# Four kept chunks of exponentials with an order of steps of their own, and the first unit's query loads issued ahead of the wait for the last keys' store

## The chip, the cores and the metric

One Trainium2 chip, all 8 of its cores: two dies of four. Each core runs the same program on its own data (two sequences of 1024 tokens, four cores to a sequence; a core redoes the shared work of its sequence and writes 32 of the 128 output columns). The metric is the device time of the slowest core in microseconds (us), as the median of several executions. The engines of a core are PE (TensorE, with its weight loads PEld), DVE (VectorE), ACT (ScalarE), POOL (GpSimd) and SP (SyncE, which here issues every DMA). Each runs its own instructions in order, and they meet at semaphores.

## The reference

Three layers on x (2 x 1024 x 128), each added to x behind a layer norm. The first and the third are the same feed-forward layer with a router: 127 of the tokens of a sequence are chosen, go through attention among themselves and an MLP, and are scattered back. The middle one, where the change lies, is causal attention with 16 heads of 8 columns:

```
q = rope(x @ Wq.T + bq); k = rope(x @ Wk.T + bk); v = x @ Wv.T + bv
scores = q @ k.T / sqrt(8), -inf above the diagonal
out = softmax(scores) @ v;  out @ Wo.T + bo
```

## The kernel before

The order of the whole is: first feed-forward layer (to about 52 us of the profile), projections of queries and keys (to about 68 us), the attention itself (about 74 to 197 us), second feed-forward layer on the core's own columns (to the end).

**Queries and keys in three parts.** A rotated query or key is written as a sum of three bf16 parts (high, middle, low), so that bf16 matmuls give the scores at nearly f32 precision. ACT and POOL or DVE make the parts into one on-chip tensor, `parts_cmp`. `store_part` (L409 to L418) stores them to a scratch tensor in device memory, six stores for each half h of the tokens (three parts, queries and keys), and SP loads them back in the layout that the matmuls want: `load_keys` (three loads for a half and a group of four heads) and `load_queries` (three loads for a unit). In between, SP waits until all six stores of the half have landed (L425, L426), because the loads read what the stores wrote. SP then loads the first two units behind the stores of half 0, and the third behind those of half 1. `cmp`, the comparison masks of the feed-forward layers, lies in the same memory as `parts_cmp`.

**Units.** Attention is cut into eight units, `UNITS`: a half of the queries (512 rows) by a group of four heads. Half 0 sees 512 keys (short units: 0, 1, 6, 7), half 1 sees 1024 (long units: 2 to 5). A unit has these steps, each with a letter in the string `STEPS`:

- `t` tile (16 in a unit): PE multiplies 128 queries of one head by all keys that they may see, and DVE takes the row maximum (L861). Four PSUM banks hold tiles. A tile of a long unit takes two banks, so PE may be two tiles ahead of DVE there, and four in a short one.
- `x` split: POOL splits the 16 maxima of a unit into three bf16 parts. `m` max: PE transposes them, ACT copies them out (`shift`, L1039), and SP writes them by a DMA (L433) into extra rows of the queries, so that the next matmuls subtract them. The first `s` of the unit waits for that DMA.
- `s` score chunk (144 in all): PE computes 512 columns of transposed scores into one of three banks, and ACT takes the exponential into a kept buffer, `p_buf` (L1028). `k` hide: POOL zeroes what lies above the diagonal (L586).
- `p` values (72): PE multiplies 256 columns of kept exponentials of four heads by the values, in f32, as four column groups of the array (L1384). When the last `p` of a unit is done, ACT copies the sums out (L1045), and `z`, a PE transpose (L1398), lets DVE divide them.
- `w` warm: PE multiplies constants, to stay busy. `T`, `J`, `n`: turn, output projection and the next norm for half 1 of the tokens.

**The order.** `STEPS` was written out ahead of time, and `attention_plan` turns it into a list. Every engine walks through this list and does its own part of each step, so that the string is the order of PE's work, and DVE's, ACT's and POOL's work follows it. `BANKS` says which PSUM bank each `s`, `m` and `z` takes. Three chunks of exponentials are kept (`CHUNKS_KEPT`): chunk e goes to buffer e modulo 3, ACT may write it only when the values steps of chunk e - 3 are done (`prob_free`), and a `p` waits for the exponentials of its chunk or for POOL's zeroing.

Of the kernel before, what the change touches and what calls it, by code (L numbers as in the profile page):

```python
# [52 lines left out]
CHUNKS = [[[(0, 0, 512)], [(1, 128, 384), (3, 384, 128)], [(2, 256, 256)]],  # L53
          [[(kb, 512, 512)] for kb in range(5)] + [[(5, 640, 384), (7, 896, 128)], [(6, 768, 256)]]]

CHUNKS_KEPT = 3

ORDER = [(u, c) for u, (h, _) in enumerate(UNITS) for c in range(len(CHUNKS[h]))]

# [36 lines left out]
def tile_banks():  # L96
# [26 lines left out]


STEPS = (
    "ttttttwtwttwtwtwttwtwtwttwtwtwtxtwwwwmttttwtwtwttwtwtwsssttsstxssktstsspkmttkpttptpstsstsstpktssptstpkttppxtst"
    "mstwwtkptzsstsssttsspststsstspppstsststsstspptsxststksstmppkppppststsstksstspstsstpptsstsstsppssttssstsppppxts"
    "ststksstzmtksspppkpptsststssstsppststssstspptsststsstsppttstxsstkttststzmttpkppppsttttsssttksppttxstsstztsttst"
    "ststsppppssttststtstsppmxssssssppkmsssppskssszkpppskssszsppskssTksppssssspkJsspkpkpnppzz")
BANKS = (  # L130
    "01201201201201201201201201021021021021021021021021021021021021021021021021021010210210210210210210210210212012"
    "01201201201201201342013420134201304213204132041320")


def attention_plan():
# [37 lines left out]
def build(nc, x_d, masks_d, pos_d, rw_d, rb_d, fqkv_d, fwo_d, fw1_d, fw2_d, ln1_d, ln2_d,  # L173
# [5 lines left out]
    with ctx:  # L179
# [113 lines left out]
        o_rec = sc[:, 0:G]  # L293
        rq, rt = (shared[:, 2 * T * i:2 * T * (i + 1)].rearrange("p (w t) -> p w t", w=2) for i in range(2))
        xnt = shared[:, 4 * T:5 * T]
        p_buf = shared[:].rearrange("p (c j q) -> p c j q", c=3, j=HG)


        qk_scr = nc.dram_tensor("qk_parts", (2, 2, G, HD, PARTS, HG, TH), bf16, kind="Internal").ap()
# [32 lines left out]
        hi_ready, rem_q_ready, rem_k_ready, mid_ready, low_q_ready, low_k_ready = (  # L332
            sem("hi_ready"), sem("rem_q_ready"), sem("rem_k_ready"), sem("mid_ready"), sem("low_q_ready"), sem("low_k_ready"))
        v_ps, v_ready = sem("v_ps"), sem("v_ready")
        stored_parts = [[sem(f"stored_parts{w}{h}") for h in range(2)] for w in range(2)]
        keys_loaded = [[sem(f"keys_loaded{h}{g}") for g in range(G)] for h in range(2)]
        queries_loaded = [sem(f"queries_loaded{u}") for u in range(len(UNITS))]
        shift_loaded = [sem(f"shift_loaded{u}") for u in range(len(UNITS))]
# [27 lines left out]
        @block.sync  # L366
        def _(sp):
            def load(done, *pairs):
                for dst, src in pairs:
                    sp.dma_start(dst, src).then_inc(done, 16)  # L370

            for h in (1, 0):
                load(loaded_x[h], (half(xa, h), half(x_d, h)))
            load(loaded_r, (rw[:], rw_d.partition_broadcast(128)), (rb[:], rb_d.partition_broadcast(128)))
            load(loaded_p, (invf[:], invf_d.partition_broadcast(128)), (pos_i[:], pos_d))
            load(loaded_m, (masks[:], masks_d))
            load(loaded_f, (ln1[:], ln1_d), (ln2[:], ln2_d), (fqkv[:], fqkv_d), (fwo[:], fwo_d), (fw1[:], fw1_d), (fw2[:], fw2_d))
            load(loaded_a, (bv[:], bv_d.unsqueeze(0)), (bo[:], bo_d.partition_broadcast(128)),
                 (wqk[:], wqk_d), (bqk[:], bqk_d), (wv[:], wv_d), (wo[:], wo_d), (rope_c[:], rope_d))


            sp.wait_ge(minus_ready, 1)
            sp.dma_start(k_set[STACK:ROWS].rearrange("p g h j t -> p (g h j) t"),
                         minus_ones[STACK:ROWS].unsqueeze(1).to_broadcast([PARTS, G * 2 * HG, TH])).then_inc(minus_loaded, 16)

            def load_keys(n, g):

                for a in range(PARTS):
                    sp.dma_start(k_set[HD * PARTS * a:HD * PARTS * (a + 1), g, n].rearrange("p j t -> p (j t)"),
                                 qk_scr[1, n, g].rearrange("d p j t -> (d p) (j t)")).then_inc(keys_loaded[n][g], 16)  # L390

            def load_queries(u, a):

                h, g = UNITS[u]
                src = qk_scr[0, h, g, :, a].rearrange("d j t -> d (j t)")
                sp.dma_start(q_set[HD * PARTS * a:HD * PARTS * (a + 1), g, h].rearrange("p j t -> p (j t)"),
                             src.unsqueeze(1).to_broadcast([HD, PARTS, HG * TH])).then_inc(queries_loaded[u], 16)

            def load_unit(u):

                h, g = UNITS[u]
                for n in range(h + 1):
                    if (n, g) not in keys_sent:
                        keys_sent.append((n, g))
                        load_keys(n, g)
                for a in range(PARTS):
                    load_queries(u, a)

            keys_sent = []  # L409

            def store_part(h, which, p):
                cols = slice(TH * h, TH * h + TH)
                if p == 2:
                    sp.wait_ge((low_q_ready, low_k_ready)[which], h + 1)
                else:
                    sp.wait_ge((hi_ready, mid_ready)[p], 2 * h + which + 1)
                sp.dma_start(qk_scr[which, h, :, :, p].rearrange("g d j t -> (g d) j t"),
                             parts[:, which, p, cols]).then_inc(stored_parts[which][h], 16)  # L418


            for h in range(2):
                for p in range(PARTS):
                    for which in range(2):
                        store_part(h, which, p)
                for which in range(2):  # L425
                    sp.wait_ge(stored_parts[which][h], 16 * PARTS)  # L426
                for u in (range(FIRST_LONG), range(FIRST_LONG, AHEAD))[h]:
                    load_unit(u)


            for u, (h, g) in enumerate(UNITS):
                sp.wait_ge(st_taken, TAKEN_BEFORE["max", u, 0] + 1)
                sp.dma_start(q_set[STACK:ROWS, g, h].rearrange("p j (i c) -> p (j i) c", c=128),  # L433
                             shift[:, u % 2, :]).then_inc(shift_loaded[u], 16)
                if u + AHEAD < len(UNITS):
                    load_unit(u + AHEAD)

            sp.wait_ge(y_ready, 5)
            sp.dma_start(out_d, result[:]).then_inc(stored, 16)
            sp.wait_ge(stored, 16)  # L440

        @block.gpsimd
        def _(gp):
# [137 lines left out]
            def hide_later(e):  # L581

                gp.wait_ge(st_taken, TAKEN_WITH[e])
                for at in diagonals(e):
                    v = p_buf[:, e % CHUNKS_KEPT, :, at:at + 128]
                    last = P.affine_select(out=v, in_=v, compare_op=ALU.is_ge, fill=0.0, base=0,  # L586
                                           pattern=[[0, HG], [1, 128]], channel_multiplier=-1)
                last.then_inc(diag_done, 1)
# [314 lines left out]
        def _(ac):  # L903
# [117 lines left out]
            def exps(e, m):  # L1021
                n = HEADS_AT_ONCE[e]
                x = TAKEN_BEFORE["st", e, m]
                ac.wait_ge(st_ps, x + 1)
                if m == 0 and e >= CHUNKS_KEPT:

                    ac.wait_ge(prob_free, e - CHUNKS_KEPT + 1)
                A.activation(p_buf[:, e % CHUNKS_KEPT, n * m:n * m + n, 0:512 // n], bank(BANK_OF["st", e, m][0]).rearrange("p (j q) -> p j q", j=n),  # L1028
                             ACT.Exp, scale=SCALE).then_inc(st_taken, 1)

            def minus_max(u):
# [32 lines left out]
        def _(pe):  # L1064
# [301 lines left out]
            def values(e, n):  # L1366
# [12 lines left out]
                for kb, q0, w in CHUNKS[h][c]:  # L1379
                    lo, hi = max(at, PIECE * n), min(at + w, PIECE * (n + 1))  # L1380
                    if lo < hi:
                        q = q0 - TH * h + lo - at
                        for j in range(HG):
                            last = M.matmul(psum[VW * j:VW * j + VW, OUTPUT_BANK, q:q + hi - lo], v_set[:, kb, HG * g + j],  # L1384
                                            p_buf[:, e % CHUNKS_KEPT, j, lo:hi], start=(c == 0 and n == 0),
                                            stop=(c == len(CHUNKS[h]) - 1))
                    at += w
                if n + 1 == len(pieces(e)):
# [117 lines left out]
```

## Time and profile before

| | us |
|---|---|
| median of 3 runs (241.96 to 243.52) | 242.55 |
| the profiled execution, device time | 242.1 |
| its span on the slowest core, core 6 | 240.4 |
| spans of the 8 cores | 238.2 to 240.4 |
| busy on core 6: PE, DVE, ACT, POOL | 215.7, 177.6, 128.3, 68.5 |

The span goes from a core's first instruction to its last. Times within it are counted from the span's start on that core. A row of a timeline gives the start, how long the merged instructions took, the engine (SPq is the queue of SP's DMA issues), the line, the operation, the tiles written and read, and how many instructions the row holds; in square brackets stands the idle time just before, with what ended it. A busy PE is not a PE at its peak, since its matmuls overlap.

### The profile page before, as it was taken

How to read it: one execution, taken by the hardware profiler on the slowest of the kernel's cores; microseconds unless marked ns; L12 is line 12 of the kernel's file. 1: busy time of each engine (PE TensorE's matmuls, PEld its weight loads, DVE VectorE, ACT ScalarE, POOL GpSimd, SP SyncE). 2: the span in 40 equal slices, each digit the busy share in tenths (PEclk: the TensorE clock that was granted, in tenths of full speed). 3: DMA queues.
4: the chain of work that ended last, by engine and by line, in shares of the span. 5: the costliest groups of instructions: out<-in, count | busy, mean ns of one | idle time of the engine just before them, and what ended most of it. 6: DMA issues, size and time to landing. Idle time of an engine off the chain costs nothing.

```text
span 240.4 us, 4993 instructions; the slowest of 8 cores (238.2 to 240.4 us)
## 1 busy us (share of the span) xinstructions
PE 215.7 (90%) x1775; PEld 117.7 (49%) x1784; DVE 177.6 (74%) x599; ACT 128.3 (53%) x303; POOL 68.5 (28%) x135
## 2 busy tenths in 40 slices
PE   6666999798876999999999999999999999789985
PEld 2326967563342433433344445445545565377672
DVE  6997687474865999999897787897840078886943
ACT  3630377313450044728867776875879953205931
POOL 4883280023572114140041023023115351005000
PEclk9995899999996799999999999999999999999999
DMA  3984000000236431305001001000000000000000
GB/s 98 267 189 156 0 3 3 0 0 0 87 128 188 135 123 55 98 1 151 1 3 51 3 1 52 3 0 5 0 5 3 3 1 3 0 0 3 1 3 22
DMA packets 6774, 11.08 MB, mean 46 GB/s; under 512 B 2172, under 2 KB 4572, under 8 KB 6493
## 3 DMA queue, kind: packets, MB, share of 16 engines
q1 hardware_dynamic: 6749, 10.76, 15.5%
q8 instruction: 14, 0.23, 0.4%
q14 instruction: 11, 0.09, 0.1%
HBM read 8.86 MB, written 1.70 MB: 44 GB/s over the span
## 4 chain that ended last, share of the span: by engine, by line
PE 41%; issue 7%; DVE 5%; POOL 2%; POOLq 0%; ACT 0%; DVEq 0%
PE psum L1068 26%; PE psum L1384 12%; PE psum L1398 1%; POOL rstd L514 1%; DVE stats L626 1%; DVE slots_t L675 1%; POOL shared L530 1%; DVE xa L882 1%; DVE parts_cmp L655 1%; PE psum L1404 0%; POOL base L536 0%; DVE slots_t L679 0%; DVE mv L630 0%; POOL base L537 0%; PE psum L1082 0%
## 5 line engine op out<-in xcount | busy, mean ns | idle before, releaser
L861 DVE CUSTOM_DVE_ANT_0 hidden<-psum,diagmask 128x128 bf16<-128x128 f32 (+7 forms) x128 | 89.0, 754 | 16.0 <-PE psum L1068 13.9
L1028 ACT ACTIVATE shared<-psum 128x512 f32<-128x512 f32 x144 | 74.9, 607 | 26.6 <-PE psum L1068 26.1
L1068 PE MATMUL psum<-k,q 72*128 72x512 bf16 (+1 forms) x192 | 50.4, 340 | 5.2 <-DMA q<-qk_parts 3.9
L1068 PE MATMUL psum<-q,k 75*128 75x512 bf16 (+2 forms) x192 | 45.5, 327 | 0.1
L1384 PE MATMUL psum<-shared,v 128*32 128x256 f32 (+1 forms) x640 | 37.8, 363 | 0.2 <-ACT rope_c L1045 0.2
L1068 PE MATMUL psum<-ones 128*128 128x512 bf16 x114 | 33.9, 410 | 2.4 <-DVE ones L789 2.1
L1068 PEld LDWEIGHTS psum<-k,q 72*128 72x128 bf16 x192 | 15.6, 100 | 29.8 <-DVE mx L861 15.2
L586 POOL TENSOR_SCALAR_AFFINE_SELECT shared<-shared 128x512 f32<-128x512 f32 x32 | 19.8, 635 | 31.0 <-ACT shared L1028 30.8
L1068 PEld LDWEIGHTS psum<-q,k 75*128 75x128 bf16 x192 | 16.4, 97 | 18.5 <-ACT shared L1028 6.3
L1384 PEld LDWEIGHTS psum<-shared,v 128*32 128x32 f32 x640 | 16.9, 109 | 16.1 <-issue 6.7
L597 POOL CAST max_of<-mx 128x16 bf16<-128x16 f32 x8 | 1.6, 196 | 63.1 <-DVE mx L861 54.9
L1068 PEld LDWEIGHTS psum<-ones 128*128 128x128 bf16 x122 | 11.9, 105 | 12.5 <-issue 3.8
L655 DVE SCALAR_TENSOR_TENSOR parts_cmp<-psum,xn,later 128x512 bf16<-128x512 f32 (+7 forms) x16 | 12.0, 811 | 0.7 <-PE psum L1082 0.7
L949 ACT ACTIVATE shared<-shared,nmx 128x127 f32<-128x127 f32 x32 | 12.3, 386 | 0.1
L521 POOL TENSOR_TENSOR rs<-ms,neghalf 128x1 f32<-128x1 f32 x4 | 2.3, 564 | 32.0 <-DVE ms L661 32.0
L908 ACT ACTIVATE xn<-xa,nmr,rstd 128x128 f32<-128x128 f32 x16 | 6.5, 482 | 8.4 <-POOL nmr L516 8.4
L514 POOL TENSOR_TENSOR rstd<-veps,neghalf 128x4 f32<-128x4 f32 x6 | 6.3, 1048 | 16.2 <-DVE veps L634 16.2
L861 DVE DVE_READ_ACCUMULATOR2_ANT mx<- 128x1 f32 x128 | 10.6, 83 | 0.0
L1068 PE MATMUL psum<-xn,slots_t 128*128 128x141 f32 x32 | 6.3, 371 | 4.2 <-DVE slots_t L675 4.2
L928 ACT ACTIVATE ht<-psum,ln 128x128 f32<-128x128 f32 x2 | 0.7, 367 | 17.0 <-PE psum L1180 17.0
L1039 ACT ACTIVATE shift<-psum 48x128 bf16<-48x128 f32 x8 | 2.1, 268 | 13.5 <-PE psum L1068 13.4
L1068 PE MATMUL psum<-shared,wqk 128*128 128x512 f32 x16 | 7.4, 603 | 2.0 <-ACT shared L985 2.0
(200 smaller groups left out, 306.9 us busy)
## 6 DMA issues: line engine op xcount, KB each, us to landing
k<-qk_parts SPq DMA_DIRECT2D x24, 96.0 KB
q<-qk_parts SPq DMA_DIRECT2D x24, 96.0 KB
qk_parts<-parts_cmp SPq DMA_DIRECT2D x12, 128.0 KB, 2.1
masks<-in_masks SPq DMA_DIRECT2D x1, 1024.0 KB, 8.0
rope_c<-in_rope SPq DMA_DIRECT2D x1, 1024.0 KB
xa<-in_x SPq DMA_DIRECT2D x2, 256.0 KB, 3.3
fw<-in_fw SPq DMA_DIRECT2D x2, 256.0 KB, 7.8
fwo<-in_fwo SPq DMA_DIRECT2D x1, 256.0 KB, 6.8
```

Of the source, the lines that this page charges most:

```text
L514: P.tensor_tensor(half(rstd, h), half(veps, h), neghalf[:, 0:HB], ALU.pow).then_inc(rstd_ready, 1)
L530: P.tensor_tensor(ktm[:, hs], kt[:].unsqueeze(1).to_broadcast([128, HG, 128]), headmask[:, hs].unsqueeze(2).to_broadcast([128, HG, 128]), ...
L586: last = P.affine_select(out=v, in_=v, compare_op=ALU.is_ge, fill=0.0, base=0, pattern=[[0, HG], [1, 128]], channel_multiplier=-1)
L626: V.bn_stats(stats[:, k], x[:, k]).then_inc(vec_step, 1)
L655: V.scalar_tensor_tensor(cmp[:, CMP_AT[k]:CMP_AT[k + 1]], wrow[:, 128 * k:T], xn[:, k, AUX_W:AUX_W + 1], later[:, 0:T - 128 * k], ALU.is_l ...
L675: V.tensor_scalar(slots_t[:, k], iota_row[:], rcol[:, k:k + 1], None, ALU.is_equal).then_inc(slots_t_ready, 1)
L861: V.tensor_tensor_reduce(out=junk_v[:, x % 3, 0:n], in0=psum[:, first_bank:first_bank + (n + 511) // 512].rearrange("p a c -> p (a c)")[:, ...
L908: last = A.activation(xn[:, k, 0:D], x[:, k], ACT.Identity, bias=nmr[:, k:k + 1], scale=rstd[:, k:k + 1])
L949: last = A.activation(prob[:, h, 0:KEEP], sc[:, h, 0:KEEP], ACT.Exp, bias=nmx[:, h:h + 1], scale=-1.0, accum_out=prob_sum[:, h:h + 1])
L1028: A.activation(p_buf[:, e % CHUNKS_KEPT, n * m:n * m + n, 0:512 // n], bank(BANK_OF["st", e, m][0]).rearrange("p (j q) -> p j q", j=n), AC ...
L1068: return M.matmul(out, w, m, start=start, stop=stop)
L1384: last = M.matmul(psum[VW * j:VW * j + VW, OUTPUT_BANK, q:q + hi - lo], v_set[:, kb, HG * g + j], p_buf[:, e % CHUNKS_KEPT, j, lo:hi], sta ...
```

## The change

It keeps four chunks of exponentials in place of three. The fourth buffer is the first 4096 columns of `parts_cmp` read as f32, the room of all query parts and the first key part. So ACT's first write to it (chunk 3) waits until all stores of half 1 have landed. For those waits each store gets a semaphore of its own (12 in place of 4). A new string of steps and one of banks take the place of the old ones: 20 warm steps in place of 23, the same steps else, in another order.

SP no longer waits for all six stores of half 0 before it issues any load. It waits for a query store and issues the first unit's load of that part, three times over, then waits for the three key stores, then issues the first unit's three key loads, and goes on to the second unit. Before, the first unit's keys came first and its queries behind them.

```
-CHUNKS_KEPT = 3
+CHUNKS_KEPT = 4
...
 STEPS = (
-    "ttttttwtwttwtwtwttwtwtwttwtwtwtxtwwwwmttttwtwtwttwtwtwsssttsstxssktstsspkmttkpttptpstsstsstpktssptstpkttppxtst"
-    "mstwwtkptzsstsssttsspststsstspppstsststsstspptsxststksstmppkppppststsstksstspstsstpptsstsstsppssttssstsppppxts"
-    "ststksstzmtksspppkpptsststssstsppststssstspptsststsstsppttstxsstkttststzmttpkppppsttttsssttksppttxstsstztsttst"
-    "ststsppppssttststtstsppmxssssssppkmsssppskssszkpppskssszsppskssTksppssssspkJsspkpkpnppzz")
+    "ttttttwtwttwtwtwttwtwtwttwtwtwtxtwtwwmtttwtwtwttwtwtwsstsststxstksstmpkptststpktsstpptsststsksstsptkstpktptptx"
+    "tmtptzztsstssstsstspststsstsstspsstsststsstppkppxpptmstsstsstspkpsktsststsstppptsststsstsppstsststsstsppppxpptmss"
+    "tstksstspkptsststsksstsppptsststsstsppstsststsstsppppxpsttmtststttsksttstsppkptsttsstkztsttstsstpxpptmststtstts"
+    "tststtsppstststsppxppmsszssssspkppssskssspkpppskszszsssssskTspkpppsssskJpsksppkpnppzz")
...
-        p_buf = shared[:].rearrange("p (c j q) -> p c j q", c=3, j=HG)
+        p_buf = [a.rearrange("p (j q) -> p j q", j=HG)
+                 for a in (*(shared[:, HG * 512 * c:HG * 512 * (c + 1)] for c in range(3)), parts_cmp[:, 0:HG * 1024].bitcast(f32))]
...
-                for which in range(2):
-                    sp.wait_ge(stored_parts[which][h], 16 * PARTS)
-                for u in (range(FIRST_LONG), range(FIRST_LONG, AHEAD))[h]:
+                for p in range(PARTS):
+                    sp.wait_ge(stored_parts[0][h][p], 16)
+                    if h == 0:
+                        load_queries(0, p)
+                for p in range(PARTS):
+                    sp.wait_ge(stored_parts[1][h][p], 16)
+                if h == 0:
+                    load_keys(0, 0)
+                for u in (range(1, FIRST_LONG), range(FIRST_LONG, AHEAD))[h]:
                     load_unit(u)
...
                 ac.wait_ge(st_ps, x + 1)
+                if m == 0 and e == 3:
+                    for which in range(2):
+                        for p in range(PARTS):
+                            ac.wait_ge(stored_parts[which][1][p], 16)
                 if m == 0 and e >= CHUNKS_KEPT:
 
                     ac.wait_ge(prob_free, e - CHUNKS_KEPT + 1)
-                A.activation(p_buf[:, e % CHUNKS_KEPT, n * m:n * m + n, 0:512 // n], bank(BANK_OF["st", e, m][0]).rearrange("p (j q) -> p j q", j=n),
+                A.activation(p_buf[e % CHUNKS_KEPT][:, n * m:n * m + n, 0:512 // n], bank(BANK_OF["st", e, m][0]).rearrange("p (j q) -> p j q", j=n),
```

POOL's zeroing and PE's values step take the buffer from the same list. The two lines of banks are replaced as well: the three banks in turn almost throughout, two more (the tiles' own, once all tiles are done) in the last 34 takings.

## Rows read from the trace of the kernel before

**Rows 1.** Cores: span and mean granted clock of two cores.
```profile
core 0: 238.4 us, clock 0.971
core 2: 239.0 us, clock 0.969
```

**Rows 2.** Timeline of PE: cores 6, 6, 0 and 2, where the attention starts.
```profile
69.73 0.81 PE L1068 MATMUL psum<-ones 128*128 128x512 bf16 x3
74.48 1.55 PE L1068 MATMUL psum<-k,q 72*128 72x128 bf16 x6 [3.94 <-DMA q<-qk_parts]
...
72.64 1.54 PE L1068 MATMUL psum<-k,q 72*128 72x128 bf16 x6 [3.46 <-DMA q<-qk_parts]
...
72.32 1.24 PE L1068 MATMUL psum<-k,q 72*128 72x128 bf16 x6 [1.66 <-DMA q<-qk_parts]
```

**Rows 3.** Timeline of SP's DMA issues, core 6 (some rows from narrower windows).
```profile
64.51 1.89 SPq L417 DMA_DIRECT2D qk_parts<-parts_cmp  x3
68.02 1.15 SPq L389 DMA_DIRECT2D k<-qk_parts  x3
68.80 0.36 SPq L389 DMA_DIRECT2D k<-qk_parts  x1
69.21 2.19 SPq L396 DMA_DIRECT2D q<-qk_parts  x3
70.75 0.64 SPq L396 DMA_DIRECT2D q<-qk_parts  x1
...
81.39 2.12 SPq L396 DMA_DIRECT2D q<-qk_parts  x3
84.22 0.79 SPq L433 DMA_DIRECT2D q<-shift  x1
```

**Rows 4.** DMA issues: count, size of each, median us from issue to landing.
```profile
qk_parts<-parts_cmp SPq DMA_DIRECT2D x12, 128.0 KB, 2.1
```

**Rows 5.** Windows, core 6: stretch, length, busy us by engine, PEclk, DMA share, GB/s.
```profile
103.65:193.62 89.97, 89.43 (x861) 41.97 (x863) 63.95 (x174) 68.47 (x137) 18.58 (x46) 1.00 0.06 19
74.48:103.65 29.17, 28.26 (x178) 11.23 (x180) 27.89 (x95) 10.29 (x21) 5.96 (x15) 0.90 0.36 110
```

**Rows 6.** The same view: core 6, then core 0, then core 2.
```profile
73.00:74.00 1.00, 0.00 (x0) 0.00 (x0) 0.00 (x0) 0.00 (x0) 0.59 (x1) 0.87 0.84 188
...
78.00:80.00 2.00, 2.00 (x13) 0.92 (x12) 1.83 (x9) 0.00 (x0) 0.00 (x0) 0.96 0.28 80
...
78.00:80.00 2.00, 2.00 (x8) 0.73 (x7) 1.47 (x9) 0.00 (x0) 0.00 (x0) 0.50 0.11 38
```

**Rows 7.** Timeline of PE, core 6, towards the end of the attention.
```profile
182.78 1.04 PE L1068 MATMUL psum<-q,k 75*128 75x512 bf16 x4
183.65 0.60 PE L1398 MATMUL psum<-ident,rope_c 128*128 128x128 f32 x4
184.18 1.51 PE L1384 MATMUL psum<-shared,v 128*32 128x256 f32 x32
185.62 1.05 PE L1068 MATMUL psum<-q,k 75*128 75x384 bf16 x8
...
189.37 0.38 PE L1068 MATMUL psum<-q,k 75*128 75x512 bf16 x1
189.68 1.08 PE L1384 MATMUL psum<-shared,v 128*32 128x256 f32 x24
...
194.25 2.37 PE L1384 MATMUL psum<-shared,v 128*32 128x256 f32 x48 [0.20 <-ACT rope_c L1045]
196.55 1.44 PE L1398 MATMUL psum<-ident,rope_c 128*128 128x128 f32 x8
```

**Rows 8.** Waits, 103.65 to 193.6 us: waiter <- releaser: total us, times, longest.
```profile
PEld psum L1068 <- DVE mx L861: 8.2, 25, 0.5
...
PEld psum L1384 <- ACT shared L1028: 1.7, 4, 0.4
```

**Rows 9.** Timeline of PE, core 6: two tile steps behind a run of tiles.
```profile
167.08 0.79 PE L1068 MATMUL psum<-k,q 72*128 72x384 bf16 x2
```

More of the change, by code:

```diff
@@ L125 @@
 STEPS = (
-    "ttttttwtwttwtwtwttwtwtwttwtwtwtxtwwwwmttttwtwtwttwtwtwsssttsstxssktstsspkmttkpttptpstsstsstpktssptstpkttppxtst"
-    "mstwwtkptzsstsssttsspststsstspppstsststsstspptsxststksstmppkppppststsstksstspstsstpptsstsstsppssttssstsppppxts"
-    "ststksstzmtksspppkpptsststssstsppststssstspptsststsstsppttstxsstkttststzmttpkppppsttttsssttksppttxstsstztsttst"
-    "ststsppppssttststtstsppmxssssssppkmsssppskssszkpppskssszsppskssTksppssssspkJsspkpkpnppzz")
+    "ttttttwtwttwtwtwttwtwtwttwtwtwtxtwtwwmtttwtwtwttwtwtwsstsststxstksstmpkptststpktsstpptsststsksstsptkstpktptptx"
+    "tmtptzztsstssstsstspststsstsspstsststsstppkppxpptmstsstsstspkpsktsststsstppptsststsstsppstsststsstsppppxpptmss"
+    "tstksstspkptsststksstsppptsststsstsppstsststsstsppppxpsttmtststttsksttstsppkptsttsstkztsttstsstpxpptmststtstts"
+    "tststtsppstststsppxppmsszssssspkppssskssspkpppskszszsssssskTspkpppsssskJpsksppkpnppzz")
 BANKS = (
-    "01201201201201201201201201021021021021021021021021021021021021021021021021021010210210210210210210210210212012"
-    "01201201201201201342013420134201304213204132041320")
+    "01201201201201201201201201201201201201201201201201201201201201201201201201201201201201201201201201201201201201"
+    "20120120120120123401234012340123401243012430124301")
 def attention_plan():
@@ L334, in build @@
         v_ps, v_ready = sem("v_ps"), sem("v_ready")
-        stored_parts = [[sem(f"stored_parts{w}{h}") for h in range(2)] for w in range(2)]
+        stored_parts = [[[sem(f"stored_parts{w}{h}{p}") for p in range(PARTS)] for h in range(2)] for w in range(2)]
         keys_loaded = [[sem(f"keys_loaded{h}{g}") for g in range(G)] for h in range(2)]
@@ L407, in load_unit @@
                     load_queries(u, a)
-            keys_sent = []
+            keys_sent = [(0, 0)]
             def store_part(h, which, p):
@@ L417, in store_part @@
                 sp.dma_start(qk_scr[which, h, :, :, p].rearrange("g d j t -> (g d) j t"),
-                             parts[:, which, p, cols]).then_inc(stored_parts[which][h], 16)
+                             parts[:, which, p, cols]).then_inc(stored_parts[which][h][p], 16)
             for h in range(2):
@@ L584, in hide_later @@
                 for at in diagonals(e):
-                    v = p_buf[:, e % CHUNKS_KEPT, :, at:at + 128]
+                    v = p_buf[e % CHUNKS_KEPT][:, :, at:at + 128]
                     last = P.affine_select(out=v, in_=v, compare_op=ALU.is_ge, fill=0.0, base=0,
@@ L1384, in values @@
                             last = M.matmul(psum[VW * j:VW * j + VW, OUTPUT_BANK, q:q + hi - lo], v_set[:, kb, HG * g + j],
-                                            p_buf[:, e % CHUNKS_KEPT, j, lo:hi], start=(c == 0 and n == 0),
+                                            p_buf[e % CHUNKS_KEPT][:, j, lo:hi], start=(c == 0 and n == 0),
                                             stop=(c == len(CHUNKS[h]) - 1))
```

## The prediction

> **What bounds the kernel now.** I first read the spans of the cores, then the start of the attention on PE. On each core PE runs out of work there and waits until the first unit's queries have landed: 3.94 us on core 6 (74.48, against 70.54 where 69.73 + 0.81 ends), 3.46 on core 0, 1.66 on core 2 [rows 2]. From that first tile to the end of the span is nearly one number: 240.4 - 74.48 = 165.9 on core 6, 238.4 - 72.64 = 165.8 on core 0, 239.0 - 72.32 = 166.7 on core 2 [rows 1, 2]. So whatever brings the first tile forward should bring the end forward by as much, within a microsecond.
>
> Then I split the attention at 103.65, the first tile of unit 3 (the 49th t of the string). Before it, DVE's row maxima fill 27.89 of 29.17 us; behind it DVE has 26 us free and PE is busy for 89.43 of 89.97 [rows 5]. So the first stretch goes at DVE's pace, whatever PE does between the tiles, and the second at PE's. In the second, a shorter list of PE work is a shorter time; in the first, it is worth nothing.
>
> **The loads of unit 0.** SP's last store is the last of three issues in 64.51 to 66.40; the keys are issued at 68.02, when all stores have landed, the queries from 69.21, the last of them at 70.75 [rows 3], and its data let PE go at 74.48, 3.73 us after. Now three query loads go first, at 66.45, the last once its own store is in (issued at about 65.2, plus 2.1 us [rows 4], is 67.3; SP reaches it at 67.95). They hold SP 2.19 us, to 68.64. The last key store (65.8 + 2.1 = 67.9) is in by then, the three keys follow at 68.68, and the third is issued 0.78 later (68.80 - 68.02), at 69.46. How long after its issue a key load lands no row shows. The fast bound is the stores' 2.1 us, which gives 71.56; the slow one the queries' 3.73, which gives 73.19. I take 3.0, a little past the middle, since the keys now run between two sets of queries: 72.46. The first tile comes 74.48 - 72.46 = 2.0 us earlier (1.3 to 2.9). PE's list ends at 70.54, so PE is not in the way.
>
> The DMA engines were 0.84 busy while the last query load landed [rows 6], so a load that shares them is slower. The Trainium skill (DMA: Bandwidth & Descriptors, Issuing engines are not separate DMA queues) says that all DMAs end on the same 16 engines and interleave there. By that rule the early queries slow the keys behind them: the slow bound holds, the gain here is 1.3, and the sum below 3.5.
>
> Behind it SP is 68.02 - 66.45 = 1.6 us earlier too, less than PE. Unit 2's queries are issued until 83.51 and unit 0's maxima follow at 84.22 [rows 3]; shifted by 1.6 and 2.0 these are 81.9 and 82.2, so nothing queues there, but only by 0.3. The added waits are met when SP reaches them. ACT's wait at chunk 3 is for stores issued before 81.39, while the first scores come after the load of 84.22: nothing.
>
> **The clock.** Core 2 had the shortest wait and still the longest way to the end, 166.7: its granted clock is still 0.50 at 78 to 80 (1.2 GHz, the lower level), where core 0 is back at 0.96 [rows 6]; there DVE idles 0.53 of 2 us on core 2 and 0.17 on core 0. A wait of about 2 us in place of 3.94 is no proof against the fall, and the fall may now lie further into the tiles. Price: nothing to 0.9 us (166.7 - 165.8). I take 0.3.
>
> **The order of steps.** Prices from one stretch of PE [rows 7]. An s: four from 182.78 to 183.65, 0.22 each; a w, also 512 columns, the same. A p: three pieces (32 matmuls) from 184.18 to 185.62 are 1.44, five (48) from 194.25 to 196.55 are 2.30, so 0.43 each and 0.15 for the run; the s just before a run takes 0.31 (189.37 to 189.68) in place of 0.22. A run of p thus costs 0.24 beside its pieces. Counted in the two strings from the 49th t on: 126 s become 124, 65 p 64, 2 w none, and runs of p 25 become 22 (32 become 28 in all). That takes 2 x 0.22 + 0.43 + 2 x 0.22 + 3 x 0.24 = 2.0 us from the stretch that PE bounds. The two s and the p go to the first stretch, which loses a run and a w and is DVE's: nothing, as long as DVE covers it; else 0.5 us comes back. The other two warm steps saved are there too.
>
> PE's waits within the second stretch: the weight loads wait 8.2 us in 25 places for a row maximum [rows 8], of which the loads' overlap hides most, for PE itself idles 89.97 - 89.43 = 0.54. One such place is plain: tiles of 384 and 512 columns take 0.79 from 167.08. Of that 0.17 is the last one's drain (four s take 1.04, the next step starts after 0.87), and 896 columns at an s's pace are 0.38, so 0.24 is lost [rows 7, 9]. It follows four tiles in a row; the new string has at most three. I count two such places, 0.5 us. Bounds: the change of order may make ten such waits more (-2.4) or end most of the 25 (8.2, of which ten places at 0.24, 2.4, are my end). The fourth buffer by itself frees ACT from waits for PE's values, and PE from waits for exponentials, 1.7 us in 4 places [rows 8]; those overlap with the above, so I count nothing and keep it in the range.
>
> **Sum.** 2.0 + 2.0 + 0.5 - 0.3 = 4.2 us. The profiled execution took 242.1 (span 240.4 and 1.7 around it), 0.45 below the median of 242.55. So 237.9 for it, and **238.3 us** as a median, 1.7% less.
>
> **The rivals.**
> 1. *Only the start pays.* PE is busy in 89.43 of 89.97 us [rows 5], but what it is busy with may be waiting for the other engines, so that work taken away turns to wait. Against it: DVE has 26 us free there. 242.55 - 2.0 + 0.3 = 240.9. Chance 0.18. The Trainium skill (Perfetto Trace Analysis, Identifying the Most-Contended Engine) says that the busy share of matmuls is no good measure of how near PE is to its limit. By that rule this rival gains.
> 2. *All of it pays.* Keys land in 2.1 us, the clock costs nothing, ten waits end: 2.9 + 2.0 + 2.4 = 7.3, so 235.3. Chance 0.15.
> 3. *The early queries bring nothing.* The keys land last and as late as the queries did, since the same six loads cross the same DMA engines, busy 0.84 at the worst [rows 6]. Only the order pays, 2.5: 240.0. Against it: the six start 1.6 us earlier. Chance 0.12.
> 4. *Slower: tiles meet full banks.* In the second stretch the new order sets long tiles closer behind each other in places and values in runs of six, so that PE stands before banks that DVE has not emptied. Each costs 0.24 [rows 9]; with 18 such tiles of 80 the gain of 4.2 is gone, and at 30 the time is 242.55 - 4.2 + 7.2 = 245.6. Against it: DVE's 26 us. Chance 0.09.
>
> The forecast itself keeps 0.46. A difference of 1% (2.4 us) is about what a measurement of this kernel can tell. Below 240.1 lie nearly all of the forecast (0.43), rival 2 (0.15) and, at 240.0 on the edge, most of rival 3 (0.09), and the low side of rival 1 (0.03): faster 0.70. Slower is rival 4 beyond 245: 0.09. The rest, 0.21, is within 1%. The range goes from 235.0, just past rival 2, to 241.8, past rival 1 with a slow start (1.3 in place of 2.0 gives 241.5); rival 4 and the tails, under 2 in 10, stay out.
>
> **What the profile will show.** If the loads do as I say, SP's queue has three query issues from about 66.45, then the keys until about 69.8, and the first tile's wait ends at about 72.5 on core 6, named for keys, not queries. If the first tile is at 74, rival 3 holds. From the first tile to unit 3's first should stay near 29 us; if it grows, the early work was not DVE's to hide, or the clock fell later. From there to the end of attention's PE work, 89.97 should become about 87.5; if it stays, rival 1; if it grows with more waits of weight loads for row maxima than 25, rival 4. I am wrong in kind if the span behind the first tile grows, and in size if the key loads land outside 2.1 to 3.7 us.

## The result and the profile after

The changed kernel takes **240.14 us** (median of 4 runs, 239.17 to 241.00) against 242.52 (4 runs) for the kernel before: a ratio of 0.9903 with an interval of 0.9883 to 0.9924, so 2.4 us or 1.0% faster, right at the 1% that was taken as what can be told from no change. It lies inside the range and on the side forecast, but the forecast was 238.3: of 4.2 us a little over half came. Of the four ways that stood beside the forecast, the third (the early queries bring nothing, only the order pays, 240.0) describes it best. In single executions of some kernels below the clock fell for much longer on one die or on both; the ratios leave these out, and kernels with too few executions for a ratio are judged by their profiled one.

The profiled execution took 240.51 and its span is 238.8 on core 3, the slowest; before it was 240.4 on core 6, so 1.6 more. Cores of the changed kernel, span and mean granted clock (those of before stand in [rows 1]):

```profile
core 3: 238.8 us, clock 0.970
core 6: 236.2 us, clock 0.971
```

SP's issues on core 3 (start, us, engine, line, operation, tiles, count; the second of the two rows of keys is from a narrower window, and its first load is the third key load of unit 0):

```profile
61.38 5.09 SPq L418 DMA_DIRECT2D qk_parts<-parts_cmp  x6
66.51 2.15 SPq L397 DMA_DIRECT2D q<-qk_parts  x3
68.80 2.79 SPq L390 DMA_DIRECT2D k<-qk_parts  x6
...
69.79 1.80 SPq L390 DMA_DIRECT2D k<-qk_parts  x4
71.63 2.05 SPq L397 DMA_DIRECT2D q<-qk_parts  x3
...
80.31 2.12 SPq L397 DMA_DIRECT2D q<-qk_parts  x3
84.15 0.80 SPq L440 DMA_DIRECT2D q<-shift  x1
```

The queue does what was forecast, to 0.15 us: three query loads from 66.51 (66.45 forecast), the third key load at 69.79, 8.41 behind the first store (8.28 forecast). Right behind it come six loads of unit 1, from 70.2 on. Now PE on the same core, at the start, around unit 3's first tile, and at the last turn of the sums:

```profile
69.71 1.03 PE L1079 MATMUL psum<-ones 128*128 128x512 bf16 x4
74.15 1.54 PE L1079 MATMUL psum<-k,q 72*128 72x128 bf16 x6 [3.42 <-DMA k<-qk_parts]
...
105.54 0.55 PE L1079 MATMUL psum<-k,q 72*128 72x512 bf16 x2 [0.24 <-DVE mx L868]
106.02 0.24 PE L1079 MATMUL psum<-ident_bf,max_of 128*48 128x128 bf16 x1
106.42 0.60 PE L1079 MATMUL psum<-k,q 72*128 72x512 bf16 x2 [0.16 <-DVE mx L868]
...
109.81 0.39 PE L1079 MATMUL psum<-q,k 75*128 75x512 bf16 x1 [0.30 <-DVE rope_c L881]
...
197.22 0.55 PE L1415 MATMUL psum<-ident,rope_c 128*128 128x128 f32 x3 [0.24 <-DVE rope_c L881]
```

The wait at the start is named for keys now, but it is still 3.42 us, against 3.94 in [rows 2], and ends at 74.15 instead of 72.5: 4.36 us after the third key load was issued. The first tile is 0.33 us earlier, not 2.0.

The two stretches of the prediction follow, on both sides of unit 3's first tile. The second is ended here at the last turn of the sums (PE's transpose of the last divided sums: line 1404 before, at 198.71 on core 6, and line 1415 after, at 197.22 on core 3), so that both kernels are cut at the same work. Windows of the kernel before: stretch, length, busy us of PE, PEld, DVE, ACT and POOL with counts, PEclk, DMA share, GB/s.

```profile
103.65:198.71 95.06, 93.90 (x923) 44.70 (x925) 68.58 (x200) 70.62 (x140) 21.68 (x51) 1.00 0.06 18
103.65:112.00 8.35, 8.14 (x64) 3.49 (x66) 8.03 (x19) 4.08 (x9) 1.46 (x5) 1.00 0.27 77
```

The same of the changed kernel, core 3, with its first stretch and a part of that below:

```profile
103.79:197.22 93.43, 92.13 (x915) 44.00 (x911) 69.12 (x200) 69.32 (x138) 20.98 (x50) 1.00 0.06 18
103.79:112.00 8.21, 7.50 (x60) 3.03 (x56) 8.14 (x19) 3.23 (x7) 0.83 (x4) 1.00 0.22 63
...
74.15:103.80 29.65, 29.19 (x191) 11.85 (x192) 28.13 (x95) 11.62 (x23) 6.64 (x16) 0.89 0.35 108
76.00:80.00 4.00, 4.00 (x14) 1.63 (x13) 3.36 (x17) 0.00 (x0) 0.00 (x0) 0.50 0.47 161
```

The second stretch is 1.63 shorter. PE's work in it fell by 1.77 (93.90 to 92.13) and its idle time rose by 0.14 (1.16 to 1.30): up to 112 us it idles 0.71 where it idled 0.21, behind that 0.60 where it idled 0.94. The rows of PE above show the new waits: around unit 2's maxima and turns, from 105 to 110, PE stands twice before tiles that DVE has not emptied, and once before a bank whose turned sums DVE has not taken out. The first stretch is 29.65 against 29.17 [rows 5], with the clock at 0.50 from 76 to 80. So the 1.6 us of the span are -0.33 (first tile) + 0.48 (first stretch) - 1.63 (second) - 0.1 (rest).

### The profile page after: what moved, and what is told of

It is laid out like the page before. It is cut to its first block, busy times and chain, and to the rows that moved or that the text cites. A ratio compares the mean times of both kernels' runs of the same rounds, so it can differ in the third digit from the quotient of the medians.

```text
span 238.8 us, 5000 instructions; the slowest of 8 cores (236.2 to 238.8 us)
## 1 busy us (share of the span) xinstructions
PE 215.8 (90%) x1781; PEld 117.7 (49%) x1781; DVE 178.4 (75%) x599; ACT 128.3 (54%) x303; POOL 68.6 (29%) x135
## 4 chain that ended last, share of the span: by engine, by line
PE 64%; DVE 16%; ACT 7%; DMA 4%; issue 4%; SPq 3%; POOL 2%; DVEq 0%
PE psum L1079 44%; PE psum L1395 14%; DVE parts_cmp L662 4%; ACT shared L956 4%; DVE hidden L868 3%; DMA rb<-in_rb 2%; DVE slots_t L682 2%; DMA k<-qk_parts 2%; PE psum L1167 1%; PE psum L1409 1%; DVE scr L647 1%; SPq L418 1%; POOL rstd L521 1%; SPq L397 1%; PE psum L1175 1%
## 5 line engine op out<-in xcount | busy, mean ns | idle before, releaser
L1039 ACT ACTIVATE shared<-psum 128x512 f32<-128x512 f32 x108 | 56.8, 607 | 12.0 <-PE psum L1079 11.5
L1079 PE MATMUL psum<-k,q 72*128 72x512 bf16 (+1 forms) x192 | 51.6, 341 | 4.3 <-DMA k<-qk_parts 3.4
L1079 PE MATMUL psum<-q,k 75*128 75x512 bf16 (+2 forms) x192 | 46.7, 327 | 0.3 <-DVE rope_c L881 0.3
L1079 PE MATMUL psum<-ones 128*128 128x512 bf16 x121 | 36.3, 412 | 2.1 <-DVE ones L796 2.1
L1395 PE MATMUL psum<-shared,v 128*32 128x256 f32 (+1 forms) x480 | 28.6, 362 | 0.2 <-ACT rope_c L1056 0.2
L593 POOL TENSOR_SCALAR_AFFINE_SELECT shared<-shared 128x512 f32<-128x512 f32 x24 | 14.9, 634 | 31.2 <-ACT shared L1039 30.2
L1039 ACT ACTIVATE parts_cmp<-psum 128x512 f32<-128x512 f32 x36 | 19.2, 602 | 2.8 <-PE psum L1079 2.6
L1395 PEld LDWEIGHTS psum<-shared,v 128*32 128x32 f32 x480 | 13.0, 109 | 11.7 <-issue 4.6
L1395 PE MATMUL psum<-parts_cmp,v 128*32 128x256 f32 (+1 forms) x160 | 10.3, 362 | 0.0
```

The source lines that it names most:

```text
L1039: A.activation(p_buf[e % CHUNKS_KEPT][:, n * m:n * m + n, 0:512 // n], bank(BANK_OF["st", e, m][0]).rearrange("p (j q) -> p j q", j=n), AC ...
L1079: return M.matmul(out, w, m, start=start, stop=stop)
```

## The experiments

All kernels were read the same way, on the timelines of all 8 cores of the profiled execution, and the means are in one table: us from the first store of half 0 to the issue of the third query load and of the third key load of unit 0 and to PE's first tile; from there to unit 3's first tile; from there to the last turn of the sums; and from the first store to the end of the span, which leaves out what lies ahead of the changed code. Times are medians of all executions, or the profiled execution where that is said; ratios are to runs of the kernel before on the same chip.

| kernel | q issue | k issue | first tile | first stretch | second | store to end | time | ratio |
|---|---|---|---|---|---|---|---|---|
| before | 9.41 | 7.43 | 13.08 | 29.14 | 95.05 | 178.84 | 242.52 | |
| after | 6.71 | 8.39 | 12.80 | 29.30 | 93.43 | 177.09 | 240.14 | 0.9903 [0.9883, 0.9924] |
| x1 loads only | 6.68 | 8.36 | 12.67 | 29.03 | 95.05 | 178.31 | 241.99 | 0.9983 [0.9966, 1.0000] |
| x2 order only | 9.72 | 7.74 | 13.23 | 29.44 | 93.43 | 177.68 | 241.05 | 0.9945 [0.9923, 0.9967] |
| x3 fourth buffer only | 9.63 | 7.67 | 13.44 | 29.17 | 95.06 | 179.26 | 242.14 | 0.9989 [0.9971, 1.0006] |
| x4 unit 1 held | 6.61 | 8.29 | 11.82 | 35.71 | 93.41 | 182.51 | 247.82 | 1.0187 [1.0134, 1.0239] |
| y2 five more runs of p | 6.57 | 8.24 | 12.50 | 29.30 | 94.64 | 178.05 | 241.63 (profiled) | |
| y3 held, stores by ACT | 6.66 | 8.33 | 12.11 | 29.50 | 93.43 | 176.60 | 240.42 | 0.9927 [0.9900, 0.9954] |
| y4 half 1's stores first | 6.69 | 8.37 | 12.08 | 29.66 | 93.43 | 176.76 | 239.96 | 0.9917 [0.9889, 0.9946] |
| y5 old loads, held | 9.60 | 7.64 | 12.70 | 34.57 | 93.42 | 182.26 | 247.06 (profiled) | |
| z1 12 warm steps | 6.67 | 8.35 | 12.71 | 28.57 | 93.43 | 176.31 | 239.22 | 0.9868 [0.9838, 0.9899] |
| z2 turns later | 6.71 | 8.38 | 12.71 | 29.39 | 95.35 | 179.01 | 248.76 (profiled) | |
| z4 all of these | 6.74 | 8.41 | 12.26 | 29.71 | 97.59 | 181.12 | 250.78 | 1.0254 [1.0211, 1.0298] |

### The parts alone

The changed kernel with the old string, banks and three buffers (the loads stay changed):

```
-CHUNKS_KEPT = 4
+CHUNKS_KEPT = 3
-STEPS, BANKS: new
+STEPS, BANKS: those of before
```

> The kernel before with the new order of loads alone (three kept chunks, old strings). Theory (the early queries bring little, since the keys now land 4.1 us after their issue in place of the 2.1 to 3.7 I allowed): the first tile stands 12.8 us behind the first store of half 0 as in the changed kernel (mean of its 8 cores; 13.1 before), everything behind the first tile is as before, time 0.3 us less, ratio 0.998 to 1.000. Rival (the loads are worth 2 us and something else in the changed kernel eats them): first tile about 11 us behind the first store, time 240.5.

The changed kernel with SP's loads as before:

```
-            keys_sent = [(0, 0)]
+            keys_sent = []
...
+                for which in range(2):
+                    for p in range(PARTS):
+                        sp.wait_ge(stored_parts[which][h][p], 16)
+                for u in (range(FIRST_LONG), range(FIRST_LONG, AHEAD))[h]:
```

> The changed kernel with the old order of loads (four kept chunks and the new strings stay). Theory (the order is worth 1.6 us and is nearly the whole gain): from the first tile of unit 3 to the last turn of sums 93.4 us as in the changed kernel (95.1 before), first tile 13.1 us behind the first store, time 240.7 to 241.0, ratio 0.993. Rival (the loads carry the gain): ratio 0.998 or more.

The same loads as before and the old string and banks, with four buffers:

```
 CHUNKS_KEPT = 4
-STEPS, BANKS: new
+STEPS, BANKS: those of before
```

> The kernel before with four kept chunks, and nothing else: old strings, old order of loads. Theory (the fourth buffer is only what the new order needs, since ACT and PE hardly waited for buffers): from the first tile of unit 3 to the last turn of sums 95.1 us as before, ratio 0.999 to 1.001. Rival (the buffer itself frees ACT and PE, up to the 1.7 us that PE waited for exponentials): 93.4 us, ratio 0.993.

The loads alone bring 0.53 us from store to end and a ratio whose interval ends at 1.0000; the order alone brings 1.16 and 0.55%. The two add up to 1.69 against the 1.75 of both together: neither needs the other. The fourth buffer alone leaves the second stretch at 95.06, the 95.05 of before: by itself it is worth nothing, as forecast. That the new string needs it could not be tried: with three buffers an exponential of the new string would wait for values that stand behind it in PE's own list, and PE would wait for itself.

PE's first tiles with the loads changed alone, core 1:

```profile
73.90 1.35 PE L1074 MATMUL psum<-k,q 72*128 72x128 bf16 x6 [3.02 <-DMA k<-qk_parts]
```

And with the order changed alone, core 7:

```profile
74.83 1.54 PE L1074 MATMUL psum<-k,q 72*128 72x128 bf16 x6 [4.29 <-DMA q<-qk_parts]
```

The name of the late load changes with the order of the issues, the time hardly: one set of loads is waited for in place of the other.

### What holds the keys: the loads behind them

The changed kernel, where SP waits for unit 0's keys before it issues unit 1's loads:

```
                 if h == 0:
                     load_keys(0, 0)
+                    sp.wait_ge(keys_loaded[0][0], 16 * PARTS)
                 for u in (range(1, FIRST_LONG), range(FIRST_LONG, AHEAD))[h]:
```

> The changed kernel, but SP waits until unit 0's keys have landed before it issues unit 1's loads. Theory 1 (the keys are slow because the queries were issued just ahead of them): the third key load still lands about 4 us after its issue, first tile 12.8 us behind the first store, time as the changed kernel or up to 0.5 us more from SP's later work. Theory 2 (unit 1's loads, issued right behind, slow them): it lands 2.5 to 3 us after its issue, first tile about 11.6 us behind the first store, time 1 us less than the changed kernel, about 239.

The third key load is issued at the same place (8.29 against 8.39), and the first tile comes 3.53 behind it instead of 4.41. So the six loads issued *behind* the keys cost them 0.9 us. The DMA engines show it: one window of the changed kernel's core 3 (first tile at 74.15), then of the held kernel's core 6 (72.88):

```profile
72.00:73.00 1.00, 0.00 (x0) 0.00 (x0) 0.00 (x0) 0.00 (x0) 1.00 (x1) 1.00 0.81 131
...
72.00:73.00 1.00, 0.12 (x2) 0.15 (x3) 0.00 (x0) 0.00 (x0) 1.00 (x1) 1.00 0.00 0
```

With unit 1's loads behind the keys the engines are 0.81 busy from 72 to 73; without them they are through. The kernel is nevertheless 4.5 us slower than before, where about 239 was expected, and core 6 shows why. Its SP issues around unit 0's maxima:

```profile
82.46 2.12 SPq L397 DMA_DIRECT2D q<-qk_parts  x3
84.62 0.80 SPq L441 DMA_DIRECT2D q<-shift  x1
```

Its PE at that place:

```profile
84.88 0.38 PE L1080 MATMUL psum<-ones 128*128 128x512 bf16 x1
87.43 0.60 PE L1080 MATMUL psum<-q,k 75*128 75x512 bf16 x2 [2.18 <-DMA q<-shift]
```

And windows of it, columns as above:

```profile
84.00:88.00 4.00, 1.71 (x9) 0.54 (x8) 2.29 (x12) 0.14 (x1) 0.00 (x0) 1.00 0.44 140
88.00:92.00 4.00, 4.00 (x15) 1.74 (x13) 2.50 (x6) 3.15 (x6) 1.48 (x5) 0.50 0.23 78
...
104.00:108.00 4.00, 4.00 (x28) 1.78 (x27) 3.18 (x7) 3.42 (x7) 0.64 (x1) 0.87 0.00 0
```

Holding SP moves unit 2's query loads to 82.46 to 84.58, and the load of unit 0's maxima is issued behind them at 84.62, though the first tile was earlier. The first score chunk waits for it, PE stands for 2.18 us, and then the granted clock is at 0.50 (1.2 GHz) from 88 to 105. In that stretch PE is busy all of the time and DVE, which sets the pace there otherwise, is not. The changed kernel's core 6, with its first tile at 71.50 (72.88 on the held core), has PE busy in the same window:

```profile
84.00:88.00 4.00, 3.79 (x22) 1.55 (x21) 3.94 (x15) 2.96 (x6) 1.15 (x5) 1.00 0.40 127
```

On 7 of the 8 cores of the held kernel the clock falls in this place, on some for a shorter time. Core 2, the one without it, waits 0.95 us there and has a first stretch of 31.06 instead of 38.11 on core 6: up to 7 us are the clock's.

The same hold with the loads in their old order:

```
                 for u in (range(FIRST_LONG), range(FIRST_LONG, AHEAD))[h]:
                     load_unit(u)
+                    if u == 0:
+                        sp.wait_ge(keys_loaded[0][0], 16 * PARTS)
+                        sp.wait_ge(queries_loaded[0], 16 * PARTS)
```

> The new strings and four kept chunks with the old order of loads (keys, then queries, behind all six stores), and unit 1's loads held until unit 0's queries and keys are in. Only the first tile is read. Theory (the loads right behind a load slow it, in either order): the last query lands 2.6 to 3 us after its issue in place of 3.6, first tile about 12.4 us behind the first store (13.2 with the same order and nothing held, 11.8 with the new order and unit 1 held). Rival (only the new order has its last load slowed): 13.2 us.

Here the late load is the third query load, and it is used 3.10 us after its issue (12.70 - 9.60). With the same string, the same order of loads and nothing held it is 3.51 (13.23 - 9.72), and 3.67 in the kernel before (13.08 - 9.41): 0.4 to 0.6 from the loads behind it, less than the 0.8 that was expected of the first tile. The second fall of the clock is there again on 7 cores, so it belongs to the hold and not to the new loads.

Two ways to keep unit 1's loads off the keys without a later SP. The stores of half 1 issued by ACT, with SP free for the hold:

```
+            load_keys(0, 0)
+            sp.wait_ge(keys_loaded[0][0], 16 * PARTS)
+            load_unit(1)
...
+                ac.dma_start(qk_scr[which, 1, :, :, p]...).then_inc(stored_parts[which][1][p], 16)
```

> The changed kernel with unit 1's loads held until unit 0's keys are in, as in the run that lost its gain to a late load of the maxima, and with half 1's six stores issued by ACT, which is free then, so that SP comes to unit 2's loads and the maxima in time. Theory (unit 1's loads slowed the keys by 1 us, and SP's lateness cost the rest): first tile 11.8 us behind the first store, from it to unit 3's first tile 29.3 us as in the changed kernel, ratio to the kernel before 0.986, about 1 us under the changed kernel. Rival (half 1's stores, now issued sooner, slow the keys as unit 1's loads did): first tile 12.5 us or more, ratio 0.990 or more.

And the stores of half 1 by SP ahead of unit 1's loads, without any hold:

```
+            load_keys(0, 0)
+            for p in range(PARTS):
+                for which in range(2):
+                    store_part(1, which, p)
+            load_unit(1)
```

> The changed kernel with half 1's stores issued by SP ahead of unit 1's loads in place of behind them. Theory (whatever loads follow the keys closely slow them, and the stores, which SP can only issue from about 71 us on, follow less closely): first tile about 12 us behind the first store; unit 1's loads are issued some 4 us later and land about when DVE is done with unit 0, so from the first tile to unit 3's first 29.3 to 30.5 us; ratio 0.988 to 0.995. Rival (half 1's stores slow the keys as much): first tile 12.8 us, ratio 0.992 or more.

Both bring the first tile 0.7 us forward (12.11, 12.08 against 12.80), with no second fall. SP's issues of the latter, core 7:

```profile
68.62 1.41 SPq L390 DMA_DIRECT2D k<-qk_parts  x3
70.07 3.71 SPq L418 DMA_DIRECT2D qk_parts<-parts_cmp  x6
73.82 1.52 SPq L390 DMA_DIRECT2D k<-qk_parts  x3
```

Its PE:

```profile
73.02 1.35 PE L1082 MATMUL psum<-k,q 72*128 72x128 bf16 x6 [2.47 <-DMA k<-qk_parts]
```

But 0.2 to 0.36 of it goes again in the first stretch, and the times (0.9927 and 0.9917, where 0.986 was expected of the first) cannot be told from that of the changed kernel (0.9903). The clock fits this: on core 7 the first tile is at 73.02 in place of 74.04, but the granted clock from 80 to 82 is 0.89 in place of 0.91, so it is back no sooner and more of the slow time lies on the tiles. Even with nothing at all issued behind them (the held kernel) the keys are in use 3.5 us after the third one's issue; which part of that is the queries ahead of the keys, and which a load on its own, no run here separates.

### The price of a run of values

Five places of the new string where `pps` became `psp` or `ppt` became `ptp` (two of them shown): the same steps, five more runs of p.

```
-spkpsktsststsstppptsststsstsppstsststsstsppppxpptmss
+spkpsktsststsstpptpsststsstspsptsststsstsppppxpptmss
...
```

> The changed kernel with five places of its string altered from p p s to p s p (or p p t to p t p), so that PE does the same work with 27 runs of values in place of 22 behind the first tile of unit 3. Theory (a run costs PE 0.24 us beside its pieces, and PE sets the pace there): from that tile to the last turn of sums 93.4 + 5 x 0.24 = 94.6 us. Rival (PE waits there anyway, so runs are free): 93.4 us.

The second stretch is 94.64 on every core, 1.21 more than 93.43, or 0.24 for each run: the price that was read from [rows 7].

### The clock at the start

More warm steps ahead of the first tile:

```
-            keep_warm(4, 6)
+            keep_warm(12, 6)
```

> The changed kernel with 12 warm steps in place of 4 ahead of the first tile, so that PE works 8 x 0.22 = 1.7 us longer into its wait for the keys. Theory (the clock falls at 72 to 81 us because PE is idle for 2 to 3.4 us before the first tile, and that costs the stretch up to unit 3 some 0.7 us: 29.3 us on the mean of the cores, 28.8 on those where the clock was back soonest): the clock stays at its upper level or falls on fewer cores, the stretch is 28.6 us, ratio to the kernel before 0.987 to 0.988. Rival (a wait of even 1 us lets it fall): stretch 29.3 us, ratio 0.990.

This is the fastest kernel here: 239.22, 0.9868 of before. Its interval overlaps that of the changed kernel (0.9903), but its first stretch is on no core longer than the shortest there, 28.8. The first tile hardly moves (12.71 against 12.80), and the first stretch is 28.57 instead of 29.30. Start of PE on cores 2, 3 and 5:

```profile
69.60 2.75 PE L1079 MATMUL psum<-ones 128*128 128x512 bf16 x12
73.56 1.24 PE L1079 MATMUL psum<-k,q 72*128 72x128 bf16 x6 [1.21 <-DMA k<-qk_parts]
...
74.09 1.24 PE L1079 MATMUL psum<-k,q 72*128 72x128 bf16 x6 [1.67 <-DMA k<-qk_parts]
...
72.33 1.24 PE L1079 MATMUL psum<-k,q 72*128 72x128 bf16 x6 [1.88 <-DMA k<-qk_parts]
```

One window of cores 2 and 3:

```profile
76.00:80.00 4.00, 3.89 (x19) 1.09 (x18) 4.00 (x21) 0.00 (x0) 0.00 (x0) 1.00 0.43 143
...
76.00:80.00 4.00, 3.94 (x15) 1.60 (x15) 3.97 (x22) 0.00 (x0) 0.00 (x0) 0.59 0.47 164
```

Eight more matmuls fill 1.7 us of a wait that is there anyway. On four cores (1, 2, 5 and 7) the clock stays at 2.4 GHz in the first tiles and the first stretch is 28.4; on the other four it falls only after the first tiles, for half as long as on most cores of the changed kernel, and the stretch is 28.8. DVE is busy for all of 76 to 80 on both, where it was for 3.36 of 4 us above. The changed kernel's cores take from 28.8 (core 0, where its fall is as short) to 29.8 (core 6, from 71.50 to 101.31). So the fall costs 0.4 to 1.4 us in a stretch that DVE bounds. The length of the one wait does not decide whether it comes: core 5 waited 1.88 us and kept its clock, core 3 waited 1.67 and lost it. That PE has no tiles ahead of DVE there, and so can't feed it at 1.2 GHz, fits these rows but was not tested by itself.

### The turns around unit 2

The first two z moved to later places, where PE has no wait:

```
-    "tmtptzztsstssstsstspststsstsspst...
+    "tmtpttsstssstsstspstzstsstsspzst...
```

> The changed kernel with the two turns of sums (zz) that stand just behind unit 2's last steps of tiles moved apart and some 18 and 26 steps later, into unit 3. Theory (the new order set them where DVE is two long tiles behind, so that the next scores wait for DVE to empty their bank, 0.3 us of PE idle and more behind it): from unit 3's first tile to the last turn 92.9 to 93.1 us in place of 93.4. Rival (PE would wait for row maxima there instead): 93.4 us.

And these with the stores of half 1 first and the 12 warm steps:

> All three together: half 1's stores ahead of unit 1's loads, 12 warm steps, the two turns later. Theory (they add up): first tile 12.1 us behind the first store, 28.6 us from there to unit 3's first tile, 92.9 to 93.1 to the last turn; against the changed kernel 0.7 + 0.7 + 0.4 = 1.8 us less, 238.3, ratio to the kernel before 0.983. Rival (a sooner first tile only lengthens the stretch behind it): ratio 0.988 or more.

Moving the turns was wrong: the second stretch is 94.24 on seven cores, 0.8 longer, and 103.12 on core 0. A wait of PE on core 0:

```profile
107.16 0.50 PE L1079 MATMUL psum<-k,q 72*128 72x512 bf16 x2 [0.60 <-DVE mx L868]
```

And windows of core 0:

```profile
104.00:108.00 4.00, 3.11 (x20) 0.92 (x21) 4.00 (x11) 0.94 (x3) 0.37 (x2) 1.00 0.16 40
...
120.00:130.00 10.00, 10.00 (x58) 4.35 (x60) 4.68 (x10) 3.36 (x6) 1.46 (x5) 0.50 0.00 0
130.00:134.00 4.00, 4.00 (x41) 1.98 (x37) 2.72 (x7) 2.60 (x6) 0.07 (x1) 1.00 0.07 14
```

DVE is busy for all of 104 to 108: at that point it is still the bound, and the two turns filled PE while it waited for DVE. Without them PE idles 0.9 of 4 us, and on core 0 the clock then stayed at 1.2 GHz from 109.5 to 130, in a stretch that PE bounds: 8.9 us. Why one core of eight fell here is open. With all three edits together three cores fell in that stretch (108 to 132).

There the 12 warm steps bring nothing on top of the earlier stores: first tile and first stretch together are 41.97, against 41.28 with the warm steps alone. PE on core 3, where the clock never fell in the first stretch, shows what stands in the way:

```profile
78.40 0.22 PE L1082 MATMUL psum<-k,q 72*128 72x128 bf16 x1 [1.85 <-DMA q<-qk_parts]
```

This is unit 1's first tile. All eight cores stand before it, for 0.6 to 1.9 us; with the warm steps alone PE has no such wait, and with the earlier stores alone one of 1.1 us on core 5 and hardly any elsewhere. Issuing half 1's stores first makes unit 1's loads some 4 us later. While the first tiles ran at 1.2 GHz that cost little; once they run at 2.4 GHz, PE comes to unit 1 before its queries are in. On three of these cores the clock then fell as well, at 80 to 81. So the two edits do not add up, as the rival had it, and the warm steps alone are the best version.

## Why the prediction was right in part and wrong in part

**First tile 2.0 us earlier: wrong, 0.3.** The step that failed is the time from the issue of the third key load to its use. It was bounded by 2.1 (the stores) and 3.73 (the query loads before) and taken as 3.0; it is 4.36 on core 3, 4.41 as a mean, outside both bounds. The issues themselves were right to 0.15. What the working missed stands in its own sentence "the keys now run between two sets of queries": six loads behind them were counted as a reason for the middle, not as a price. Holding them takes off 0.9 of the 1.4 that the size was off; the last 0.5 isn't settled. Rival 3 had the outcome (the first tile at 74) at 0.12, but put it to unit 0's own six loads; the hold shows that unit 1's loads, issued behind them, cost 0.9. The Trainium skill (DMA: Bandwidth & Descriptors, Issuing engines are not separate DMA queues) says that all DMAs end on the same 16 engines and interleave. The held loads agree with it, 0.9 us from work issued later; the gain of 1.3 that the prediction drew from that rule was itself too large, since it let only the loads ahead count.

**The clock, 0.3: about right on the profiled core, next to nothing as a mean.** The first stretch grew by 0.48 on the profiled core and by 0.16 as a mean, and 0.16 of either is the new order's, as shown next. The warm steps show what the fall costs in all, at least 0.7 us as a mean, and it was there before as well as after.

**The order, 2.0: the mechanism right, the size 1.77 in PE's work.** PE's busy time fell by 1.77 where 2.03 was counted. The price of a run, 0.24, was confirmed exactly. Where the other 0.26 lies was not traced. The counts are those of the kernel's own string; as printed under "The change", its second and third line have four letters too many (three s and a t), and the first stretch saves one warm step, not the two that the prediction names last. The stretch split at unit 3's first tile held: what left the second stretch was saved. But what went into the first was not free, as the prediction counted it. Where the granted clock is the same, 0.90, the changed kernel takes 29.33 there (core 1, below) and the kernel before 29.17 [rows 5]; where it is 0.94, 28.77 (core 0) and 28.60 (core 7 before). So of the 0.5 that would come back if DVE did not cover it, about 0.16 did.

```profile
73.20:102.53 29.33, 28.87 (x190) 11.75 (x191) 28.03 (x95) 11.61 (x23) 6.66 (x17) 0.90 0.35 109
```

**Tile waits, 0.5 gained: wrong in sign, 0.14 lost.** PE idles 1.30 in place of 1.16. Weight loads wait for row maxima 9.3 us in 28 places, where it was 8.2 in 25 [rows 8]:

```profile
PEld psum L1079 <- DVE mx L868: 9.3, 28, 0.6
```

The step looked only at runs of tiles and treated the 26 us that DVE has free as lying everywhere. Up to 112 us DVE has none: it is busy for 8.14 of 8.21 there, and PE idles 0.50 more. Behind that it idles 0.34 less, so the gain was there, but smaller, and the loss ahead of it was not counted. Rival 4 had this wait in mind with 18 places or more; there are three more.

**Rival 1 (only the start pays) fell.** It was the other way around. The rule that it drew on, of the Trainium skill (Perfetto Trace Analysis, Identifying the Most-Contended Engine), that the busy share of matmuls is no good measure of PE's distance from its limit, did not decide here: 1.77 us less of busy PE made 1.63 us less time.

**Right:** the fourth buffer by itself 0 (95.06 against 95.05); a first stretch near 29; the wait named for keys; nothing queues between unit 2's queries and unit 0's maxima on SP. The margin there is not the 0.3 us that was forecast, though: on core 3 the queries are issued until 82.43 and the maxima at 84.15, 1.7 us later, since the first tile came later than forecast. The held kernel used this margin up, with the maxima right behind the queries at 84.62.

**The sum.** Forecast 2.0 + 2.0 + 0.5 - 0.3 = 4.2; found on the profiled cores 0.33 + 1.77 - 0.14 - 0.48, with 0.1 in the rest, 1.6. The medians differ by 2.4 (1.8 to 2.8 by the interval), since the profiled execution before was 0.45 under its median and that of after 0.37 over it; that 0.8 was not located. That the time lies inside the range is in part luck: of the two terms of 2.0 only the order's held, and the range was wide enough to do without the other.

## What to carry to other kernels

Here a load on the critical path paid for what was issued behind it (4.41 us from issue to use against 3.53): bound its landing time by rows with the same company on both sides, and look for a place for the later loads that costs the queue nothing. Read anew who waits for those later loads once the work ahead of them is faster: here a wait that slow tiles had hidden came out when they were sped up. Where the bound changes inside a stretch, read the free time of the other engine in the few microseconds around the edit, not in the stretch: the two turns that looked misplaced were filling PE exactly where DVE had nothing free. A wait that cannot be removed can still be filled, and here eight matmuls that compute nothing brought more than any of the edits to the loads.

## What was not expected of the hardware

- A single wait of PE of 2.18 us at 85 us (core 6 of the held kernel) was followed by 17 us at 1.2 GHz, although PE was busy all the time from 88 on; behind 0.95 us (core 2) the clock stayed. At the start [rows 6] and the window above show it low until 80 or 81. So the stretch lost several times the wait itself here (up to 7 us for 2.2).
- At the start the fall came behind waits of 3.4 to 4.3 us, and also behind 1.66 us [rows 2] and 1.67 us (core 3 with 12 warm steps); behind 1.21 us (core 2) and 1.88 us (core 5 with 12 warm steps) it did not. So the length of the last wait alone does not tell, and what else decides is open.
- The last of a set of 96 KB loads was in use 3.1 us after its issue at the least and 4.4 at the most (means of 8 cores), by what was issued around it, where a store of 128 KB lands in 2.1 us [rows 4].
